# TensorE's order within a slot: the summation of four slots back ahead of du*B for the next scan

## The diff under test

In each slot TensorE's two main calls change places: first the summation of the half block four slots back, then du*B of this slot. The pieces of the slot follow as before. No other engine's order is touched.

```diff
                     for m in range(SLOTS):
                         s = SLOTS * j + m
+                        if 0 <= s - LAG < SLOTS * NG:
+                            sum_half(s - LAG)
                         if 0 <= j < NG:
                             bu_half(s)
-                        if 0 <= s - LAG < SLOTS * NG:
-                            sum_half(s - LAG)
                         if 0 <= j < NG:
                             scan_piece(j, m, i)
```

## What the kernel has to compute

```python
def step(state, inp):
    d_t, b_t, c_t, u_t = inp
    dA = jnp.exp(d_t[..., None] * A)
    state = dA * state + (d_t * u_t)[..., None] * b_t[:, None, :]
    y_t = jnp.einsum('bdn,bn->bd', state, c_t)
    return (state, y_t)
...
y = ys.transpose(1, 2, 0) + D[None, :, None] * xc
y = y * jax.nn.silu(z)
out = jnp.einsum('bdl,ed->ble', y, W_out) + b_out
```

## Baseline

| | |
|---|---|
| time, median of 3 | 1386.77 us (1385.15 to 1386.77) |
| profiled execution | 1388.72 us, span 1386.9 us |
| TensorE busy | 1187.9 us, 86% of the span |
| VectorE busy | 1055.7 us, 76% |
| GpSimd busy | 818.1 us, 59% |
| ScalarE busy | 635.3 us, 46% |
| scan (line 918) | 256 x 2274 ns |
| product with C (line 832) | 256 x 2362 ns |
| reduction (line 935) | 64 x 1957 ns |

### One profiled run, no edit

One profiled execution on the slowest core, in us unless ns is written; L12 is line 12 of the kernel. 1 busy time (PEld: TensorE's weight loads), 2 busy tenths in 40 slices (PEclk: granted clock), 3 DMA queues, 4 the chain that ended last, 5 costly groups with the idle time before them and its releaser, 6 DMA issues. The chain is left out here.

```text
span 1386.9 us, 15489 instructions; the slowest of 8 cores (1376.7 to 1386.9 us)
## 1 busy us (share of the span) xinstructions
PE 1187.9 (86%) x5854; PEld 776.4 (56%) x5854; DVE 1055.7 (76%) x1003; ACT 635.3 (46%) x1031; POOL 818.1 (59%) x458
## 2 busy tenths in 40 slices
PE   3246999999999999999999999999999994888524
PEld 1113655765675666566656665675666663675312
DVE  2945979897887898789878897887888862435686
ACT  3045457356634853584457356634753411312213
POOL 0256659766955885598559666955796650121420
PEclk8567999999999999999999999999999997798655
DMA  8013003000500030022003000400030001400000
GB/s 257 30 57 142 1 17 129 24 25 9 167 0 16 32 121 1 17 79 74 1 17 135 18 16 1 152 1 1 32 122 1 0 31 45 162 1 1 0 1 15
DMA packets 23178, 67.61 MB, mean 49 GB/s; under 512 B 4672, under 2 KB 11584, under 8 KB 17472
## 3 DMA queue, kind: packets, MB, share of 16 engines
q1 hardware_dynamic: 23104, 66.63, 14.0%
HBM read 61.12 MB, written 5.51 MB: 48 GB/s over the span
## 5 line engine op out<-in xcount | busy, mean ns | idle before, releaser
L832 POOL TENSOR_TENSOR m_h<-m_h,m_c_b 128x1024 f32<-128x1024 f32 x256 | 602.8, 2362 | 280.3 <-DVE m_h L918 279.3
L918 DVE TENSOR_TENSOR_SCAN m_h<-m_dA,m_bu 128x1024 f32<-128x1024 f32 x256 | 577.4, 2274 | 46.0 <-PE m_bu L454 30.6
L686 ACT ACTIVATE m_dA<-m_delta,m_a_neg 128x504 f32<-128x504 f32 x512 | 332.5, 706 | 348.4 <-DVE m_h L918 346.3
L479 PE MATMUL m_y<-m_h,m_ident 128*128 128x256 f32 x1536 | 381.3, 391 | 0.0
L479 PEld LDWEIGHTS m_y<-m_h,m_ident 128*128 128x128 f32 x1536 | 280.7, 191 | 98.8 <-issue 62.2
L454 PE MATMUL m_bu<-m_diag,m_duT 64*128 64x256 f32 x2048 | 292.8, 405 | 23.6 <-DVE m_h L918 23.4
L454 PEld LDWEIGHTS m_bu<-m_diag,m_duT 64*128 64x128 f32 x2048 | 177.6, 187 | 154.8 <-issue 106.8
L935 DVE TENSOR_REDUCE m_reduced<-m_h 128x256 f32<-128x1024 f32 x64 | 125.3, 1957 | 0.0
L926 DVE TENSOR_TENSOR m_sz<-m_y,m_sz 128x512 f32<-128x512 f32 x32 | 22.1, 692 | 82.3 <-PE m_y L479 82.2
L894 POOL TENSOR_TENSOR m_delta<-m_delta,m_abs_log 128x512 f32<-128x512 f32 x32 | 41.7, 1303 | 44.5 <-DVE m_abs_log L970 44.5
L597 PE MATMUL m_bank_q<-m_w_out,m_sz 128*128 128x256 f32 x256 | 60.7, 380 | 1.7 <-DVE m_xtok L986 0.9
(11 more groups left out here) (290 smaller groups left out, 1314.9 us busy)
## 6 DMA issues: line engine op xcount, KB each, us to landing
m_c_b<-c_scr SPq DMA_DIRECT2D x32, 1024.0 KB, 4.8
m_xg<-in_xT SPq DMA_DIRECT2D x8, 512.0 KB, 3.6
m_xtok<-in_x SPq DMA_DIRECT2D x8, 512.0 KB, 5.9
m_cg<-in_cT SPq DMA_DIRECT2D x8, 512.0 KB, 3.9
w_ternary<-m_c_b SPq DMA_DIRECT2D x2, 1024.0 KB, 3.9
t_w<-w_ternary SPq DMA_DIRECT2D x2, 1024.0 KB, 12.4
b_tern<-w_quantised SPq DMA_DIRECT2D x1, 1536.0 KB, 9.9
m_w_in<-in_w_in SPq DMA_DIRECT2D x1, 1024.0 KB, 7.2
```

The lines of the kernel that those rows point to most:

```text
L479: last = nc.tensor.matmul(out, ident[:], h[:, s % H_RING, :, n, :].rearrange("p (b q) t -> p b q t", b=2), start=False, stop=(m % 8 == 7 a ...
L686: nc.scalar.activation(dA[:, block_no % DA_RING, :, n, 1:].rearrange("p (r q) t -> p q r t", q=2), delta[:, k % DELTA_RING, :].rearrange(" ...
L832: nc.gpsimd.tensor_tensor(h[:, s % H_RING], h[:, s % H_RING], c_b[:, nq].rearrange("p n (s t) -> p s n t", t=SEQ)[:, half * 4:half * 4 + 4 ...
L918: nc.vector.tensor_tensor_scan(h[:, s % H_RING].rearrange("p s n t -> p (s n t)"), dA[:, block_no % DA_RING, half * 4:half * 4 + 4].rearra ...
```

## On the chip

The edit cost 1.2% of the run time.

The changed kernel took 1403.49 us (median of 4), against 1386.62 us for the kernel before: 16.9 us slower, ratio 1.0121 with a 95% interval of 1.0101 to 1.0140. The profiled execution spans 1401.3 us on its slowest core. One run of 1497.42 us fell into a disturbed state of the chip and is left out of the ratio.

The account below looks back on a forecast made before the run. The prediction took TensorE to bound the scan loop (busy 127.67 of 130 us), with only its waits able to change. 1386.8 - 17 + 10 = 1380 us, 1369 to 1391 us in 8 cases of 10.

Parts of the forecast that it names:

- TensorE's waits ahead of du*B: In the scan loop, TensorE waiting until an earlier scan frees du*B's accumulator: about 20 us, of which 17 us were to go.
- The gate: VectorE's gate, which waited 66.7 us for summations, was to come free one du*B (1.14 us) sooner, letting VectorE catch up.
- the failing step: Reduced halves asked for sooner: about 1.2 us lost in slots 15 and 16 of each group, about 10 us in eight groups.
- The strongest other way named in the prediction: Later du*B starves VectorE; three of eight reduced halves per group come late, 29 us lost against 17, 1399 us; slower 0.20.
- GpSimd's products came in time: GpSimd's products were judged safe to come in time, since they run two scans ahead of their use; no cost charged.

## Looking back

### Why the prediction was wrong

The prediction was 1380 us (1369 to 1391), 17 us gained and 10 us lost; measured were 1403.49 us.

**The main cause.** The changed kernel is slower because TensorE now comes to two reduced halves (those asked for in slots 17 and 29 of the 32 of a group) before VectorE has made them; a reduced half is one whose states VectorE adds up first, for TensorE to add as one result. It waits 1.25 us in slot 17 of every group and 2.00 us in slot 29 of nearly every group, and in some of the groups TensorE's clock is halved behind the longer wait, which costs 1.6 us more. Over the whole span TensorE's waits for reduced halves rose from 2.0 to 31.3 us. With the old order put back only in the slots with a reduced half, the kernel took 1377.48 us, 26.0 us less than the changed one and less than the 1386.15 us before. With it put back in slot 17 alone it took 1394.57 us (-8.9 us), in slot 29 alone 1386.84 us (-16.7 us). With the new order in the slots with a reduced half alone it took 1388.14 us, not told apart from the kernel before: the early request is costly only together with the new order around it.

**TensorE's waits ahead of du*B (its product for the next scan) were forecast to go, 17 of 20 us: the waits went, the gain mostly did not.** Over the whole span they fell from 23.4 to 0.5 us. But a wait is the visible end of a chain, and this chain did not get shorter. From TensorE's product with the context in slot 24 (the second of line 611 in a group) it runs over ScalarE's logarithm work to a scan of VectorE, back over ScalarE to the next scan, and ends with the reduction that slot 29 needs. Before, it went from 466.98 to 482.49 + 1.95 = 484.44 us, 17.5 us:

```profile
466.98 1.02 PE L611 MATMUL m_bank_q<-m_cg,m_w_h 128*128 128x512 f32 x2
...
478.93 0.70 DVE L966 SCALAR_TENSOR_TENSOR m_bank_p<-m_square,m_bank_p 128x512 f32<-128x512 f32 x1 [0.41 <-ACT m_abs_log L752]
...
482.49 1.95 DVE L935 TENSOR_REDUCE m_reduced<-m_h 128x256 f32<-128x1024 f32 x1
...
484.49 0.30 PEld L474 LDWEIGHTS m_y<-m_reduced,m_ident 128*128 128x128 f32 x2 [0.46 <-DVE m_reduced L935]
```

After, these are its ends and three of its links (timeline of the changed kernel):

```profile
468.29 1.12 PE L611 MATMUL m_bank_q<-m_cg,m_w_h 128*128 128x512 f32 x2
...
469.46 0.60 ACT L776 ACTIVATE m_cg<-m_bank_q 128x512 f32<-128x512 f32 x1 [1.25 <-PE m_bank_q L611]
...
476.13 1.32 ACT L686 ACTIVATE m_dA<-m_delta,m_a_neg 128x504 f32<-128x504 f32 x2 [1.41 <-DVE m_h L918]
...
480.34 0.70 DVE L966 SCALAR_TENSOR_TENSOR m_bank_p<-m_square,m_bank_p 128x512 f32<-128x512 f32 x1 [1.49 <-ACT m_abs_log L752]
...
483.91 1.91 DVE L935 TENSOR_REDUCE m_reduced<-m_h 128x256 f32<-128x1024 f32 x1
```

483.91 + 1.91 - 468.29 = 17.5 us again. TensorE, with one du*B less to do and 0.76 us less to wait on its way, stood at the reduced half after 15.6 us (485.88 - 2.00 - 468.29) and waited the difference. Across that part of the group (its first matmul of line 611 to that of line 628) the change saved 0.36 us where the clock held, 29.95 for 30.31 us, and cost 1.2 us where it did not. Across the rest of the group it cost 1.6 us, of which 1.25 us are the wait in slot 17; where the other 0.4 us went was not traced.

**The gate (VectorE's product with `y` when a channel block is complete) was to come free sooner, so that VectorE catches up: only half true.** The gate did come free sooner: its waits fell from 82.2 to 29.2 us over the span. Where it mattered, in slot 26, VectorE then stood before its next operation until ScalarE was done, 1.49 us and not 0.41 us. And as every du*B came a summation later, VectorE's idle time before scans rose from 46.0 to 115.0 us. That idle time was not the cost by itself: with 24 of 32 slots in the new order VectorE still waited 43.9 us for du*B between 200 and 1080 us, in a kernel faster than the one before.

**The forecast charged about 1.2 us where no other TensorE work lies between the last du*B that counts and the reduced half, and nothing where other work does: the failing step.** It priced all reduced halves at 10 us; the waits for them grew by 29.3 us. Slot 17, which has no other work, behaved as forecast: 1.25 us in each group, by the arithmetic of a scan and a reduction against a summation and a du*B. Slot 29 has three short pieces (1.1, 0.7 and 0.6 us) and a skip term (1.0 us) between, 5.7 us from the end of du*B to the request where 4.25 us should have been enough, and waited 2.00 us all the same. The rule assumed that VectorE begins the scan as soon as its du*B is there. In slot 27 it began 3.6 us later, held up by ScalarE: du*B was done at 478.1 us, the scan started at 481.72. A sign was in the trace of the kernel before, where TensorE's weight load already waited 0.46 us for this reduced half (the last row before, above). The strongest other way named in the prediction, three reduced halves of eight coming late and 1399 us, is near to what happened: two came late in most groups, but in slot 29 for another reason than a VectorE starved of du*B, and the clock came on top.

**The clock was not in the sum.** In one such stretch of the changed kernel the granted clock over 485.90 to 490.60 us was 0.64, and du*B took 2.08 us for 1.14. This followed the waits of 2.00 us in slot 29, on every core in 3 to 5 of the seven groups that have them. With that slot's du*B made twice, once ahead of the reduced half for nobody, so that TensorE had work in the first part of the wait, the idle time was 0.72 us, the clock 1.00, and the kernel took 1396.23 us: 7.3 us faster with more work. The Trainium skill, "TensorE: Matmul & The Clock Gate", Part 1, says that the throttled state is TensorE's default and activity releases it, with 1.2 and 2.4 GHz as its two levels; the trace agrees in the levels, with the same du*B at 2.08 and 1.14 us.

**The account.** Of the 26.0 us that the slots with a reduced half cost, 7.3 us are the clock in slot 29, 16.7 - 7.3 = 9.4 us the rest of slot 29, and 8.9 us slot 17; 0.4 us are left over. Each of these is a difference of medians and good to some 2 or 3 us. Against them stands the gain of 8.7 us (interval of the ratio 0.9918 to 0.9953) that the new order brought in the other 24 slots: 26.0 - 8.7 = 17.3 us, where 16.9 us were measured. Groups in the middle of the loop became 0.9 us shorter (129.7 for 130.6 us), 7.2 us in eight; which slots bring that, and what the ends of the loop add, was not tried.

**GpSimd's products came in time**, as the prediction said: between 200 and 1080 us TensorE's weight loads waited 2.3 us for them in all, and 5.0 us before the change.

### What to carry to other kernels

A wait that disappears is a gain only if the chain behind it gets shorter; follow it back to its start and see whether the engine that arrives sooner merely waits at the next result of the same chain. When one order serves slots of different kinds (sums that TensorE does itself, and sums that it takes from a slower engine), change the order kind by kind: here the change was worth 8.7 us in one kind, and in the other it cost 26.0 us on top of that. An existing small wait, such as the 0.46 us in slot 29, can mark where an earlier request will turn into a full one, though slot 17 showed no such wait before and got one of 1.25 us. On TensorE a longer idle time can cost clock as well.

### What the runs showed of the hardware that was not expected

Idle times of 1.99 to 2.00 us in slot 29 were followed by half clock in some groups and by full clock in others of the same kernel on the same core (groups of 133.5 and 131.9 us). The idle times of 1.25 us in slot 17 were followed by full clock in every group, and so were those of 1.50 us in the kernel before between 200 and 1080 us. In the last group of that kernel, however, two shorter idle times close together were followed by half clock, with next to no DMA traffic (its timeline, then a stretch):

```profile
1095.52 0.70 PE L474 MATMUL m_y<-m_reduced,m_ident 128*128 128x256 f32 x2 [0.52 <-DVE m_reduced L935]
1097.71 1.68 PE L454 MATMUL m_bu<-m_diag,m_duT 64*128 64x256 f32 x8 [1.49 <-DVE m_h L918]
```

```profile
1097.70:1102.20 4.50, 4.49 (x16) 3.25 (x17) 4.32 (x2) 1.32 (x2) 4.46 (x2) 0.62 0.00 0
```

So the length of the last idle time alone does not settle it. In the changed kernel a lowered clock stretched du*B from 1.14 to 2.08 us and the summation after it from 1.99 to 2.42 us at 488.73 us, and was over by 490.60 us. Filling part of the idle time with a du*B that nobody reads left no such stretch between 200 and 1120 us on any of the eight cores.
